# Six out projection products of the last part moved into the scan stage, x loaded in three pieces, two x_m products in decay banks

## The chip, the cores and the metric

The kernel runs on all eight cores of one Trainium2 chip, one image for each core. Each core has a matrix engine (PE, with its weight loads shown as PEld), VectorE (DVE), ScalarE (ACT), GpSimd (POOL) and SyncE (SP), which issues most of the DMAs. The metric is the device time of the slowest core in microseconds.

## The reference

`x` is [8, 384, 32, 32]: eight images of 384 channels and 1024 tokens. Two layers follow each other, each with a residual:

```
x = x + layer0(groupnorm(x))
x = x + layer1(groupnorm(x))

layer0: t = layernorm(tokens); xm, z = split(t @ in_proj.T)          # 384 -> 768 + 768
        xc = silu(causal conv of 3 taps over xm)
        dt, B, C = split(xc @ x_proj.T); dt = softplus(dt @ dt_proj.T + b)
        h[t] = exp(dt*A) * h[t-1] + dt*xc*B      # a scan over 1024 tokens, 768 x 16 states
        y = (sum over states of h*C + xc*D) * silu(z)
        t = y @ out_proj.T                                            # 768 -> 384
        t = gelu(t @ mlp_w1.T + b1) @ mlp_w2.T + b2                   # 384 -> 1536 -> 384
layer1: a router over 4 experts, relu MLPs 384 -> 384 -> 384 of every expert, weighted
```

## The kernel before

The 1024 tokens are cut into three parts ("units") of 256, 384 and 384 tokens. Channels lie on the 128 partitions: 384 are KC = 3 blocks, 768 are KD = 6 blocks, and the scan works on groups of G3 = 3 blocks. The program is one sequence of four blocks, and all engines meet between two of them.

**The prologue** is the block of lines 584 to 660. SP loads x in two halves (line 622), then the group matrix and eight small tensors. DVE takes the statistics of each half (line 598) and aggregates them. PE makes group means and variances (line 464), ACT the scale (lines 492, 494). ACT issues the loads of the weights, beginning with `w_in`, once the last piece of x is in (line 632 waits on `s_xs[HALVES - 1]`).

**The scan stage** is the next block, and has two streams on each engine: the scan's own operations, and the dense work around it. Scan operations: POOL makes v = dt·x·B (line 799), ACT the decays (line 868) into three PSUM banks `da`, DVE scans (line 907) from there, PE transposes 128 tokens of three scanned blocks into one of three `ht` banks (line 998, a "tile", written here T k.c for chunk c of state k), and ACT, POOL and DVE (line 976) sum them with C into `yy`. Dense work: the products named Y, Z, O, M1, M2, MU, VAR, XM, XP, CT and DT, in the hand written `ORDER`. They share the two remaining banks, `dense = psum[6:8]`, in turn (`place` modulo `NDB` = 2), and `bank_free` makes PE wait for the reader of the product that held the bank before. With unit n in the scan, the stage finishes unit n-1 (O, M1, M2: "post"), does Z and Y of unit n ("mid") and prepares unit n+1 (XM, XP, DT: "pre"). Work before the first scan is the same code with n = -1.

How the two streams of an engine are merged is written out as a string of bits per engine, `WEAVE`: function `woven` takes the next dense piece for a 1 and the next scan operation for a 0, and what is left over at the end. A dense piece on PE is one product step of K = 128.

XM j (line 1303) is three matmuls into a dense bank; ACT applies the last tap (line 1326) and DVE two more (line 1338); the next XM of the same bank waits for those two. ACT's silu follows (line 1299), then XP (line 1358), whose result ACT copies to `dbc` (line 1370); its B rows go through DRAM to all partitions, and the scan begins when the first of them land (line 785).

**The finish** (function `finish`) is the rest of layer 0 for the last unit: its gated y blocks 3 to 5 (PE line 1877, DVE line 1842, POOL line 1807), the out projection O of 18 matmul steps (line 1887; nine of them, over blocks 0 to 2, go first), then the MLP in split fp32 products (lines 1774 to 1776). ACT's program there is, in order: split the first three MLP weight chunks (line 1782, each when its DMA lands), wait for the gated blocks, issue eight DMAs for layer 1 (line 1819), make `t_hi` from the three O banks (line 1822), and so on. DVE makes `t_lo` from it (line 1849), and the MLP's first product waits for `t_lo`. **Layer 1** is the last block.

Of the kernel before, what the change touches and what calls it, by code (L numbers as in the profile page):

```python
# [26 lines left out]
P = 128  # L27
# [20 lines left out]
BIAS = (0, 2, 4, KD, 2 * KD)  # L48
BIAS_BEFORE, BIAS_AFTER = {("MU", 0): 0}, {("MU", 0): 1, ("VAR", 0): 2, ("DT", G3 - 1): 3}
# [18 lines left out]
WEAVE = {'pe': '111111111111111111111111111111111111111111000010010101010100100111001110011101011001110000111011010111001011101001011010110101011001011111001001001000010000000000100101100011111111000110100100011111111001011111000110001111000111111101011011100011110011011111001010010111010011111100101111000100101111100011100011100111101100110111001110100101111000111111100011111100110111110001111111000111111000111111100000000110001010101011100011110010110010111100011100011100011110010110001110001111001010001111000110001010010010100011100110100011100101110010111001110100101111000111110001111001011100011111000111001011100011111011111111', 'dve': '1111111111111111111111111010101000000100100000001000001011010010001100000110100011000000000000100000000100100001000010000001000001000000000000001010001100010000100100000000010000000000000000000011011000000000101010100000000000101101000000000000000100000000000000100000001000000000000001000000001010000000101000000001100101100000000000011000010010000100000000000100000000000000000000000000000000000000000000000000000000000000000000000000010000000000100000000000000001000000000001000000000000000110001111', 'act': '11111111111111111111110000000000010100000000001000000100000001000001001000000100001000000000100000001000000000000100000000000000010000000000010000001000000100000000010000000000000000000000000000010001000101100000100001000001000100000000000100100010000100010001000001000000010010000010000000010000000000100000000010000001000000000100000010000000000001000000000010000000010000000000000000000010010000011000000000000100100000010000000010000000010000000010000000000000001000000001000000001000000010000010000000000000000000100000', 'pool': '000000000100000000000000110000000000101000010010001000100000110010001100000000010000000000000000000000000010000000010000100000111000001001001000000000100100000010000000000000000000000000000000000000001111', 'sync': '1000001010001111011110101111101010101111111111'}  # L68
# [16 lines left out]

JOINED = (2, 1, 1)
# [69 lines left out]
APART = [{"M", "P"} <= set(KINDS[u.n][0]) for u in ALL]  # L156


def direct(key):

    return not (APART[key[0]] and key[2] == 0)


ADDS = [t for t in OF["P"] if direct(t) or "P" in KINDS[t[0]][0][:t[1] % NS]]
# [335 lines left out]
def layer0(nc, a, sem, psum, ident, st1, gn0, eps, x_d, b_d, big, vv, xn, consts, pres, tag):  # L500

    with ExitStack() as ctx, ExitStack() as scans:
# [32 lines left out]
        def under(width, name):  # L535
# [29 lines left out]
        st0 = xc[:, 1, 0, 0:KC * NB * HALVES * 6].rearrange(  # L565
            "p (k b h s) -> p k b h s", k=KC, b=NB, h=HALVES)
# [12 lines left out]
        s_xs = [sem(f"stat_x{i}") for i in range(HALVES)]  # L579
# [3 lines left out]
        with nc.Block() as block:  # L583
            @block.vector
            def _(eng):
# [9 lines left out]
                for h in range(HALVES):  # L595
                    eng.wait_ge(s_xs[h], 16)
                    for k in range(KC):
                        dv.add(eng.bn_stats(st0[:, k, 0, h, :], xn[:, k, 2 + h * T:2 + (h + 1) * T]))
# [124 lines left out]
        def bank(name, i):  # L723

            return dense[place[(name, i)] % NDB]
# [1738 lines left out]
```

## Time and profile before

| | us |
|---|---|
| median of 3 runs | 629.33 (628.59 to 630.37) |
| the profiled execution | 628.11 |
| span of its slowest core (core 1) | 624.1 |
| spans of the others | 612.9 to 623.8 |

| engine | busy us of 624.1 | share |
|---|---|---|
| PE | 520.2 | 83% |
| DVE | 477.0 | 76% |
| ACT | 405.2 | 65% |
| POOL | 326.5 | 52% |

On core 1 the first scan starts at 48.45 us, the last sums of the scan end at 441.7, the finish begins at 450.2 and layer 1 at 505.4. A share over the whole span says little here: POOL works only in the scan stage, and each stage has another engine that is nearly full. So the stages are read one by one: tables of busy time for stretches first, then the order of the instructions where one stage passes to the next.

### The profile page before, as it was taken

Reading aid. Unit: us, or ns where it says so; the run is one execution under the profiler, and the core shown is the slowest. Engines: PE = TensorE matmul, PEld = TensorE weight load, DVE = VectorE, ACT = ScalarE, POOL = GpSimd, SP = SyncE. Lnnn points to the kernel's source line nnn. Section 1 sums busy time; section 2 is a strip of 40 time slices with the busy share of each in tenths; the row PEclk is TensorE's granted clock in tenths of the full one; section 3 lists DMA queues with packets and bytes.
Section 4 is the critical chain, followed back from the end, with each engine's and each line's share of the span. In section 5 each row is a group of like instructions: output and inputs, shape, how many; then the busy total and the mean of one; then the engine's idle time right before and its main releaser. Section 6 shows DMA issues by size and latency. Waiting matters only on the chain. (4 is left out here: it accounts for less than half of the span.)

```text
span 624.1 us, 7658 instructions; the slowest of 8 cores (612.9 to 624.1 us)
## 1 busy us (share of the span) xinstructions
PE 520.2 (83%) x2431; PEld 376.7 (60%) x2431; DVE 477.0 (76%) x723; ACT 405.2 (65%) x768; POOL 326.5 (52%) x211
## 2 busy tenths in 40 slices
PE   5894787766678989889688877899899989999995
PEld 3772454443546555567465554556569867878784
DVE  4545798888899998999999988999533575695941
ACT  1386668887667989996676988995054655433430
POOL 0006477788878787789999986878310000000000
PEclk9995798985689999999789988999999999999998
DMA  7607300055001200214920100001189200200101
GB/s 176 216 15 72 50 0 1 16 105 136 1 1 32 69 26 7 75 49 97 189 57 2 50 27 25 27 25 52 36 246 358 74 1 1 68 2 10 42 0 55
DMA packets 18869, 38.86 MB, mean 62 GB/s; under 512 B 2989, under 2 KB 10733, under 8 KB 18438
## 3 DMA queue, kind: packets, MB, share of 16 engines
q1 hardware_dynamic: 16400, 29.06, 18.7%
q10 hardware_dynamic: 2422, 9.25, 4.4%
q8 instruction: 21, 0.34, 0.2%
q14 instruction: 26, 0.21, 0.1%
HBM read 36.65 MB, written 1.65 MB: 61 GB/s over the span
## 5 line engine op out<-in xcount | busy, mean ns | idle before, releaser
L799 POOL TENSOR_TENSOR vv<-big,bb 128x1152 f32<-128x1152 f32 (+1 forms) x95 | 224.0, 2366 | 4.8 <-DMA bb<-b_rows 4.6
L907 DVE TENSOR_TENSOR_SCAN hh<-bank,hl,vv 128x384 f32<-128x384 f32 x192 | 188.6, 1004 | 6.0 <-ACT bank L868 3.0
L998 PE MATMUL bank<-ident,hh 128*128 128x128 f32 x768 | 137.9, 306 | 57.7 <-DVE hh L907 48.0
L868 ACT ACTIVATE bank<-big,a_neg 128x384 f32<-128x384 f32 (+2 forms) x288 | 148.9, 539 | 38.5 <-DVE hh L907 38.2
L998 PEld LDWEIGHTS bank<-ident,hh 128*128 128x128 f32 x768 | 100.8, 155 | 118.1 <-DVE hh L907 67.1
L976 DVE SCALAR_TENSOR_TENSOR yy<-bank,ct,yy 128x384 f32<-128x384 f32 x162 | 97.3, 603 | 20.4 <-PE bank L998 19.0
L963 POOL TENSOR_TENSOR yy<-yy,big 128x384 f32<-128x384 f32 x60 | 60.0, 1000 | 41.8 <-ACT big L950 41.5
L907 DVE TENSOR_TENSOR_SCAN hh<-bank,vv 128x512 f32<-128x512 f32 x48 | 57.7, 1211 | 10.1 <-POOL vv L799 4.6
L1173 PE MATMUL bank<-big,wring 128*128 128x256 f32 (+1 forms) x144 | 47.4, 448 | 7.2 <-ACT big L1128 3.7
L950 ACT ACTIVATE big<-bank,ct 128x384 f32<-128x384 f32 x76 | 43.0, 566 | 5.1 <-PE bank L998 5.1
L1202 PE MATMUL bank<-hid,wring 128*128 128x256 f32 (+1 forms) x144 | 41.8, 435 | 0.0
L1112 PE MATMUL bank<-xn,w_in 128*128 128x384 f32 (+1 forms) x108 | 37.2, 471 | 2.3 <-ACT hid L1185 1.9
L1310 PE MATMUL bank<-xn,w_in 128*128 128x386 f32 (+1 forms) x108 | 35.0, 460 | 2.2 <-DVE xc L1338 1.5
L1173 PEld LDWEIGHTS bank<-big,wring 128*128 128x128 f32 x144 | 24.7, 194 | 16.9 <-ACT big L1128 4.8
L1202 PEld LDWEIGHTS bank<-hid,wring 128*128 128x128 f32 x144 | 26.1, 190 | 9.7 <-DVE xn L1212 0.8
L1998 PE MATMUL bank<-hb_hi,we_hi 128*128 128x512 f32 x72 | 28.2, 391 | 1.8 <-DVE hb_lo L2121 1.8
L1998 PE MATMUL bank<-xg_hi,we_hi 128*128 128x512 f32 x72 | 28.4, 395 | 1.3 <-DVE xg_lo L2028 1.3
L963 POOL TENSOR_TENSOR yq<-yq,big 128x384 f32<-128x384 f32 x16 | 16.0, 1000 | 24.8 <-ACT big L950 24.8
L1032 ACT ACT_TABLE_LOAD x22 | 28.2, 1283 | 0.4
L2000 PE MATMUL bank<-xg_hi,we_lo 128*128 128x512 f32 x72 | 28.1, 390 | 0.0
L1999 PE MATMUL bank<-xg_lo,we_hi 128*128 128x512 f32 x72 | 28.0, 389 | 0.0
L2000 PE MATMUL bank<-hb_hi,we_lo 128*128 128x512 f32 x72 | 28.0, 389 | 0.0
(206 smaller groups left out, 870.7 us busy)
## 6 DMA issues: line engine op xcount, KB each, us to landing
wring<-in_w_m SPq DMA_DIRECT2D x24, 384.0 KB, 3.3
bb<-b_rows SPq DMA_DIRECT2D x6, 768.0 KB, 13.2
w_raw<-in_w_m SPq DMA_DIRECT2D x12, 384.0 KB, 5.8
big<-in_w_in ACTq DMA_DIRECT2D x2, 1152.0 KB, 10.6
big<-in_w1e ACTq DMA_DIRECT2D x1, 2304.0 KB, 17.1
big<-in_w2e ACTq DMA_DIRECT2D x1, 2304.0 KB, 22.8
xn<-in_x SPq DMA_DIRECT2D x2, 768.0 KB, 7.4
bb<-b_rows SPq DMA_DIRECT2D x3, 512.0 KB, 12.4
```

The source lines that it names most:

```text
L799: product = eng.tensor_tensor(vs_of(u, G3 * k, G3), wu[:, js, 0:u.T], bb[:, n:n + 1, 0:u.T].to_broadcast([P, G3, u.T]), ALU.mult)
L868: e_da.inc_by(eng.activation(da_of(u, t)[:, whole:], dt[:, j, whole:u.T], ACT.Exp, scale=a_neg[:, j, n:n + 1]))
L907: e_scan.inc_by(eng.tensor_tensor_scan(hh[:, ht0:ht0 + width], da[scan_no(u, t) % NDA][:, 0:width], vv[:, vt0:vt0 + width], first, ALU.mul ...
L950: t_sc.inc_by(eng.activation(ys[:, i % NYS, :], ht_of(key)[:, 0:G3 * P], ACT.Copy, scale=c_col(u, c, n)), key)
L963: t_ad.inc_by(eng.tensor_tensor(y, y, ys[:, i % NYS, :], ALU.add), key)
L976: t_mac.inc_by(eng.scalar_tensor_tensor(out=y, in0=ht_of(key)[:, 0:G3 * P], scalar=c_col(u, c, n), in1=y, op0=ALU.mult, op1=ALU.add), key)
L998: ins = eng.transpose(ht_of(key)[:, i * P:(i + 1) * P], hh_of(u, G3 * k + i, 1)[:, 0, c * P:(c + 1) * P], ident[:, :])
L1112: ins = eng.matmul(out[:, q, :], w_in[:, k, DI + j * P:DI + (j + 1) * P], xn[:, k, w.xcols], start=(k == 0), stop=(k == KC - 1))
L1173: ins = eng.matmul(out[:, q, :], w[:, m % 2, k, :], tt[:, k, 0:u.T], start=(k == 0), stop=(k == KC - 1))
L1202: ins = eng.matmul(bank("M2", m)[:, 0:u.T], w[:, k % HH, :], hid[:, k, 0:u.T], start=(k == 0), stop=(k == KH - 1))
L1998: eng.matmul(bank, w[0], hi, start=start, stop=False)
L2000: return eng.matmul(bank, w[1], hi, start=False, stop=stop)
```

## The change

- `PIECES`: x is loaded and its statistics are taken in pieces of 512, 256 and 256 tokens instead of two of 512. ACT's weight loads wait for the last piece, as before.
- `xm_stage`: for the first unit XM2 and XM3 go to `da[0]` and `da[1]`, the decay banks that no scan uses yet, without a wait, and XM4 and XM5 take the dense banks of XM0 and XM1.
- `early_out_pe`: six of the nine O steps of the last unit that need only the blocks 0 to 2 (those for output blocks 0 and 1) are issued at the end of PE's dense stream in the scan stage, into the two dense banks, with `stop=False`. The finish goes on accumulating in these banks, so its O banks are now `psum[6:8]` and `psum[3]`, and its MLP banks shift. PE waits there for the last reader of each dense bank and for the gates of Y0 to Y2.
- `APART` becomes an index of the chunk instead of a flag. With the `KINDS` at hand it is 0 for unit 0 and None for the others, so every test on it gives what it gave.
- All five strings of `WEAVE` are new. Their effect, worked out from `woven`: for most scan operations the number of dense pieces ahead of them changes by 0 to 2, by up to 4 or 5 in three places (T 10 and T 15 to 18 of unit 0, T 5 of unit 1). Before the last unit's T 25.0 it is 329 in both. From there PE's order is:

```
before: T25 x3, Y2, 4 M2.0, T26 x3, 4 M2.0, T27.0 T27.1, 1, T27.2, 3 M2.0, T28 x3, 5 M2.1, T29 x3,
        3, T30.0 T30.1, 1, T30.2, 3 M2.1, T31 x3, 12 M2.2
after:  T25.0 T25.1, Y2, T25.2, 5 M2.0, T26.0 T26.1, 1, T26.2, 3, T27.0 T27.1, 3 M2.0, T27.2, 2 M2.1,
        T28.0 T28.1, 1, T28.2, 3, T29 x3, 6 M2.1, T30 x3, 4 M2.2, T31.0 T31.1, 8 M2.2, T31.2, 6 O steps
```

On POOL the gates of Y0 to Y2 of the last unit come ahead of its last two additions instead of behind them. On ACT, Z3, M1.9, Z5 and M1.11 of the last unit's stage come one to two decays earlier.

```diff
+EARLY_OUT = 2
+PIECES = ((0, 512), (512, 256), (768, 256))
...
-                for h in range(HALVES):
+                for h, (t0, length) in enumerate(PIECES):
                     eng.wait_ge(s_xs[h], 16)
                     for k in range(KC):
-                        dv.add(eng.bn_stats(st0[:, k, 0, h, :], xn[:, k, 2 + h * T:2 + (h + 1) * T]))
+                        dv.add(eng.bn_stats(st0[:, k, 0, h, :], xn[:, k, 2 + t0:2 + t0 + length]))
...
-                for h in range(HALVES):
-                    eng.dma_start(xn[:, :, 2 + h * T:2 + (h + 1) * T], x_d[0, :, :, h * T:(h + 1) * T])\
-                       .then_inc(s_xs[h], 16)
+                for h, (t0, length) in enumerate(PIECES):
+                    eng.dma_start(xn[:, :, 2 + t0:2 + t0 + length],
+                                  x_d[0, :, :, t0:t0 + length]).then_inc(s_xs[h], 16)
...
-                eng.wait_ge(s_xs[HALVES - 1], 16)
+                eng.wait_ge(s_xs[-1], 16)
...
             def xm_stage(j):
+                out = da[j - 2] if v.n == 0 and j in (2, 3) else bank("XM", j)
                 def pe(eng):
                     if j == 0 and v.n == 0:
                         eng.wait_ge(s_scaled, 1)
-                    bank_free(eng, units, "XM", j)
+                    if v.n == 0 and j > 3:
+                        assert bank("XM", j) is bank("XM", j - 4)
+                        e_cv.wait(eng, v, 2 * (j - 4) + 1)
+                    elif not (v.n == 0 and j > 1):
+                        bank_free(eng, units, "XM", j)
...
+        def early_out_pe(eng, units):
+            u = ALL[NU - 1]
+            for m in range(EARLY_OUT):
+                kind, _, _, (event, at) = [s for q, s in enumerate(order)
+                                           if q % NDB == m and s[0] in units][-1]
+                event.wait(eng, units[kind], at)
+                for k in range(G3):
+                    e_gt.wait(eng, u, holds("Y", k))
+                    eng.matmul(dense[m][:, 0:u.T], w_out[:, k, m * P:(m + 1) * P],
+                               xc[:, u.par, k, 0:u.T], start=(k == 0), stop=False)
+                    yield
...
+            if name == "pe":
+                yield from early_out_pe(eng, units)
...
-    y_bank, o_bank = psum[0:G3], psum[G3:G3 + KC]
-    m_bank = psum[G3 + KC:] + psum[0:G3]
+    y_bank, o_bank = psum[0:G3], psum[G3 + KC:] + psum[G3:G3 + KC - EARLY_OUT]
+    m_bank = psum[G3 + KC - EARLY_OUT:G3 + KC] + psum[0:G3]
...
             for ks in (range(G3), range(G3, KD)):
-                for m in range(KC):
+                for m in range(EARLY_OUT if ks[0] == 0 else 0, KC):
```

## Rows read from the trace of the kernel before

**Rows 1.** The spans and granted clocks of the cores.
```profile
core 1: 624.1 us, clock 0.934
...
core 5: 623.8 us, clock 0.938
```

**Rows 2.** Busy time by stretch, core 1: stretch, its length, PE, PEld, DVE, ACT, POOL, clock, DMA.
```profile
400.00:440.00 40.00, 37.43 (x170) 23.66 (x169) 38.85 (x52) 29.32 (x48) 31.76 (x19) 1.00 0.12 40
```

**Rows 3.** Timeline of core 1, PE, from 410: start, us, operation, idle before it.
```profile
410.40 0.91 PE L1173 MATMUL bank<-big,wring 128*128 128x384 f32 x2 [0.88 <-ACT big L1128]
...
435.93 0.66 PE L998 MATMUL bank<-ident,hh 128*128 128x128 f32 x4 [0.65 <-DVE hh L907]
...
440.69 8.01 PE L1202 MATMUL bank<-hid,wring 128*128 128x384 f32 x24
450.27 1.17 PE L1877 MATMUL bank<-ident,yy 128*128 128x128 f32 x9 [1.57 <-PEq L1702]
...
451.28 11.78 PE L1887 MATMUL bank<-xc,w_out 128*128 128x384 f32 x36
...
505.40 0.88 PE L2327 MATMUL bank<-vv,ident 128*128 128x384 f32 x2 [0.71 <-PEq L1792]
```

**Rows 4.** Timeline of core 1, from XM to `dbc`.
```profile
29.47 2.88 PE L1310 MATMUL bank<-xn,w_in 128*128 128x258 f32 x12 [0.97 <-DVE xc L1338]
...
32.83 2.88 PE L1310 MATMUL bank<-xn,w_in 128*128 128x258 f32 x12 [0.48 <-DVE xc L1338]
...
37.73 0.42 ACT L1299 ACTIVATE xc<-xc 128x256 f32<-128x256 f32 x1 [0.22 <-DVE xc L1338]
38.16 1.28 ACT L1032 ACT_TABLE_LOAD   x1
39.77 0.38 ACT L1370 ACTIVATE dbc<-bank 56x256 f32<-56x256 f32 x1 [0.32 <-PE bank L1358]
```

**Rows 5.** Timeline of core 1, ACT (and its DMA issues, ACTq), then PE, in the finish.
```profile
457.75 0.36 ACTq L1819 DMA_DIRECT2D vv<-in_group  x1
...
461.73 0.64 ACTq L1819 DMA_DIRECT2D big<-in_w2e  x1
462.42 1.25 ACT L1822 ACTIVATE t_hi<-bank 128x384 fp32r<-128x384 f32 x3 [3.83 <-issue]
...
463.64 0.41 PE L1774 MATMUL bank<-t_hi,w_hi 128*128 128x384 f32 x1 [0.58 <-DVE t_lo L1849]
```

**Rows 6.** Timeline of core 1, head of the prologue: start, us, operation, idle before.
```profile
9.69 1.88 DVE L598 BATCH_NORM_STATS2 xc<-xn 128x6 f32<-128x512 f32 x3 [0.75 <-DMA xn<-in_x]
...
12.07 1.81 PEld L464 LDWEIGHTS bank<-xc,hid 128*128 128x128 f32 x14 [0.59 <-DMA hid<-in_group]
...
17.88 1.58 ACT L1229 ACTIVATE xn<-xn,gn 128x256 f32<-128x256 f32 x3 [0.53 <-PEq L583]
...
18.58 1.60 PE L1540 MATMUL bank<-ln_b,big 128*128 128x128 f32 x12 [0.97 <-DMA big<-in_w_in]
...
20.02 1.46 PE L1240 MATMUL bank<-xn,eps 128*128 128x256 f32 x6
```

**Rows 7.** Busy time by stretch on core 5, just after the first MLP product of the finish.
```profile
464.00:468.00 4.00, 4.00 (x16) 4.00 (x16) 1.52 (x2) 2.39 (x3) 0.00 (x0) 0.58 0.91 268
```

**Rows 8.** Timeline of core 1, DVE at the end of the scan stage.
```profile
448.74 0.62 DVE L1212 SCALAR_TENSOR_TENSOR xn<-bank,b,xn 128x384 f32<-128x384 f32 x1 [6.58 <-PE bank L1202]
449.39 0.56 DVE L1217 BATCH_NORM_STATS2 st<-xn 128x6 f32<-128x384 f32 x1
```

**Rows 9.** Timeline of core 4, ACT's first `t_hi`, whose finish begins at 439.86.
```profile
450.84 0.87 ACT L1822 ACTIVATE t_hi<-bank 128x384 fp32r<-128x384 f32 x2 [3.24 <-PE bank L1887]
```

**Rows 10.** Timeline of core 5, PE: the first MLP product of the finish, layer 1's first.
```profile
463.22 0.41 PE L1774 MATMUL bank<-t_hi,w_hi 128*128 128x384 f32 x1 [2.37 <-DVE t_lo L1849]
...
504.48 0.88 PE L2327 MATMUL bank<-vv,ident 128*128 128x384 f32 x2 [0.71 <-PEq L1792]
```

**Rows 11.** Waits of PE on core 1 from 464 to 506: total us, times, longest.
```profile
PE bank L1774 <- DVE w_lo L1786: 1.5, 2, 1.0
```

More of the change, by code:

```diff
@@ L155 @@
 OF = {which: [t for t in TILES if kind(ALL[t[0]], t[1], t[2]) == which] for which in "IMPA"}
-APART = [{"M", "P"} <= set(KINDS[u.n][0]) for u in ALL]
+APART = [next((c for c, kinds in enumerate(KINDS[u.n]) if {"M", "P"} <= set(kinds)), None)
+         for u in ALL]
 def direct(key):
-    return not (APART[key[0]] and key[2] == 0)
-ADDS = [t for t in OF["P"] if direct(t) or "P" in KINDS[t[0]][0][:t[1] % NS]]
+    return key[2] != APART[key[0]]
+ADDS = [t for t in OF["P"] if direct(t) or "P" in KINDS[t[0]][t[2]][:t[1] % NS]]
 GROUPS = [(u.n, g) for u in ALL for g in range(NG)]
@@ L564, in layer0 @@
             "p (k c) -> p k c", k=KC)
-        st0 = xc[:, 1, 0, 0:KC * NB * HALVES * 6].rearrange(
-            "p (k b h s) -> p k b h s", k=KC, b=NB, h=HALVES)
+        st0 = xc[:, 1, 0, 0:KC * NB * len(PIECES) * 6].rearrange(
+            "p (k b h s) -> p k b h s", k=KC, b=NB, h=len(PIECES))
         mv0 = xc[:, 1, 1, 0:KC * NB * 2].rearrange("p (k b s) -> p k b s", k=KC, b=NB)
@@ L578, in layer0 @@
         s_small, s_group, s_big = sem("small"), sem("group"), sem("big")
-        s_xs = [sem(f"stat_x{i}") for i in range(HALVES)]
+        s_xs = [sem(f"stat_x{i}") for i in range(len(PIECES))]
         s_in, s_inz, s_wout = sem("w_in_loaded"), sem("w_in_z_loaded"), sem("w_out_loaded")
@@ L1072, in pe @@
                             y = bank("Y", s)[:, q * u.T + c * P:q * u.T + (c + 1) * P]
-                            if c or not APART[u.n]:
+                            if c != APART[u.n]:
                                 ins = eng.transpose(y, yy[:, c, j * P:(j + 1) * P], ident[:, :])
@@ L1309, in pe @@
                             e_xh.wait(eng, v, k)
-                        ins = eng.matmul(bank("XM", j)[:, 0:2 + v.T], w_in[:, k, j * P:(j + 1) * P],
+                        ins = eng.matmul(out[:, 0:2 + v.T], w_in[:, k, j * P:(j + 1) * P],
                                          xn[:, k, v.t0:v.t0 + 2 + v.T], start=(k == 0),
@@ L1322, in act @@
                     e_xm.wait(eng, v, j)
-                    ps, y = bank("XM", j), xc[:, v.par, j, 0:v.T]
+                    ps, y = out, xc[:, v.par, j, 0:v.T]
                     if v.n == 0:
@@ L1333, in dve @@
                     e_xe.wait(eng, v, j)
-                    ps, y, w = bank("XM", j), xc[:, v.par, j, 0:v.T], conv_w[:, j, :]
+                    ps, y, w = out, xc[:, v.par, j, 0:v.T], conv_w[:, j, :]
                     for tap in range(2):
@@ L1875, in _ @@
                     y = y_bank[j - G3][:, c * P:(c + 1) * P]
-                    if c or not APART[u.n]:
+                    if c != APART[u.n]:
                         mm = eng.transpose(y, yy[:, c, j * P:(j + 1) * P], ident[:, :])
```

2 lines of the change are left out of this document (1 added, 1 removed).

## The prediction

> **What bounds the kernel now.** I read the spans of the cores first, then busy time by stretch, then the timelines at the three places that the change touches. The slowest cores are 1 and 5 [rows 1], and I follow core 1. In the scan stage DVE is the full engine, 38.85 of the 40 us before 440 [rows 2]. At its end PE takes over: from 405 us PE works with almost no gap (37.43 of 40 busy), and when DVE is done, twelve matmul steps of M2.2 are left and run alone, 8.01 us [rows 3]. So from about 415 us to the end of O the path is PE's own queue. In the prologue the path runs from DMA landings over PE's XM products, XP and `dbc` to the B rows, on which the first scan waits; the XM rows there show PE standing for DVE's taps [rows 4]. In the finish PE is full during O (18 steps in 11.78 us, so 0.655 us each [rows 3]), but it isn't alone. ACT's eight DMA issues end at 462.37 and `t_hi` starts at 462.42, with "issue" named as what held it, and PE's first MLP product waits for `t_lo` at 463.64 [rows 5]. PE's O, over at 451.28 + 11.78 = 463.06, and ACT's queue arrive there together.
>
> **x in three pieces.** The last statistics shrink from 512 to 256 columns. The row has 1.88 us for three of 512 [rows 6]; by width alone they would take 0.94, so up to 0.9 us is saved after the last landing. It has two covers. The means' product starts at 12.07, and what ends its wait is the landing of the group matrix [rows 6], which the statistics don't move. And PE's bias products of `w_in` stand ahead of MU: they start when `w_in` lands, 18.58, and MU runs when they are through, 20.02, while the normalised x (17.88 + 1.58 = 19.46) has been there for 0.56 us [rows 6]. `w_in` is asked for when the last piece of x is in, and the bytes ahead of that are the same. A third DMA issue on SP delays the group matrix and the eight small loads by some 0.5 us at most, less than that slack. I take 0; bounds -0.9 (both covers gone) and +0.5.
>
> **XM2 and XM3 in decay banks.** PE waited 0.97 and 0.48 us for DVE's taps ahead of XM2 and XM4 [rows 4]. Both waits go: XM0's taps are done long before PE comes to XM4. PE reaches XP 1.45 us earlier. What is late next is ACT: its silu of block 5 ends at 38.15 and a table load of 1.28 us stands between it and the copy to `dbc`, so that is free at 39.44 now, 0.33 us before the copy starts [rows 4]. ACT's taps and its other table load, ahead of the first silu, take in part of the gain as well: with XM5 1.45 us earlier, DVE's taps of block 5 and the silu behind them end some 0.9 us earlier than now. The copy then starts when the table is in: 39.44 - 0.88 = 38.56, against 39.77. That is -1.2 us (bounds -1.45, PE's whole gain, and -0.9). Everything behind it hangs on the landing of the B rows and shifts with it.
>
> **Order within the stage, up to T 25.** The counts of dense pieces return to the same 329 before T 25.0, and DVE is full there, so mostly nothing moves. One wait that did hold up the path is 0.88 us of PE for the silu of Z4 and Z5 [rows 3]; after it DVE stood too. ACT does that silu earlier in the new order. I take -0.6, with bounds -2.5 and +2.5: the strings differ all over the stage, and one more or one less stretch at half clock of the kind of core 5 is worth (1 - 0.58) x 4 = 1.7 us [rows 7].
>
> **The PE queue from T 25 to the finish.** The six O steps stand behind the last tile, not inside the stage. They add 6 x 0.655 = 3.93 us to a queue in which PE is already the bound. Against that: (1) four M2.2 steps and more are pulled ahead of T 30 and T 31, so that PE no longer waits for DVE: 0.65 [rows 3] and two waits under 0.25, -1.0 in all. (2) The first product of M2.1 and the first early O step now follow their bank's reader with one tile between, 0.39 us by the nine transposes of L1877 in 1.17 [rows 3], and that reader (DVE L1212) takes 0.62 us [rows 8]: twice 0.3, +0.6. Behind PE in this wait stand only the O steps themselves. (3) Today PE stands 1.57 us [rows 3] while DVE makes its last sum and statistics (until 449.95 [rows 8]) and the engines meet; afterwards that is hidden behind the O steps and only about 0.3 us of meeting is left: -1.3. POOL's gates move ahead of two additions, into POOL's idle time, and cost nothing as long as DVE's Y2 is early. Sum: 3.9 - 1.0 + 0.6 - 1.3 = +2.2 us for the beginning of the finish (bounds +1.2 and +3.5).
>
> **The finish.** O shrinks to twelve steps, -3.93 us, and ends at 12.8 - 3.9 = 8.9 us behind the finish's beginning (463.06 - 450.27 = 12.8 now). But ACT can't start `t_hi` before 462.42 - 450.27 = 12.15 us behind it: its chain is three weight DMAs and their splits, then eight issues from 457.75 to 462.37 [rows 5], and none of that begins before the engines have met. The change doesn't touch it. So the MLP starts 13.4 us behind the meeting, as now, PE stands idle for 4.5 us instead of 0.58, and the 3.93 us are worth 0. Core 4 has the earliest `t_hi` of all eight, 450.84 - 439.86 = 11.0 us [rows 9], still behind 8.9.
>
> **The clock after that idle stretch.** Core 5 shows it already: after 2.37 us without work PE starts the MLP, and its mean granted clock over the next 4 us is 0.58 [rows 7], so for most of them it was at 1.2 of 2.4 GHz, 1.7 us lost. Even so it reaches layer 1 after 504.48 - 463.22 = 41.3 us, core 1 at full clock after 505.40 - 463.64 = 41.8 [rows 3, 10]. The loss goes into later waits for weights, 1.5 us of PE on core 1 [rows 11]. I take +0.2.
>
> The Trainium skill, in "TensorE: Matmul & The Clock Gate", section "HAM oscillation — how this bites in real kernels", says that waits between groups of products let TensorE fall back, so that the next group runs at half rate. Core 5's rows agree, and the rule speaks against a change that makes a gap of 4.5 us; by it alone the sum would be about 1.5 us higher.
>
> **The sum.** 0 - 1.2 - 0.6 + 2.2 + 0 + 0.2 = +0.6 us. The profiled execution took 628.11 (span 624.1 and 4.0 around it), which gives 628.7. The median before is 629.33, 1.22 above that execution; on its scale it is 629.9.
>
> **Rivals.**
> - *O's saving comes through.* ACT would have to be free some 9 us into the finish. Then M1 starts 3.9 us earlier: 629.9 - 3.9 = 626.0. Against it speak the rows of both core 1 and core 4. 7%.
> - *The new order pays through the whole stage.* DVE idles now and then, mostly on tiles that PE brings late, and the prologue gives 1.2 us for certain. With 2.5 us instead of 0.6, or a stretch at half clock less: 629.9 - 2.5 = 627.4 or a little under. 18%.
> - *Slower: the gap in the finish costs PE's clock beyond what later waits take in.* Two stretches like core 5's, 3.4 us lost, less 1.5 of waits [rows 7, 11], so +1.9 in place of +0.2: 631.6. It decides when PE is still at half clock at the weights' landing, that is with over 1.5 us lost. For it: the gap is nearly twice core 5's. Against: core 5 lost nothing in the end. 12%.
> - *Slower: the new order costs.* The scan tiles of unit 0 (T 15 to 18, with up to four more dense steps ahead) come late, and one stretch at half clock is added: 629.9 + 1.9 = 631.8. 10%.
> - That the change doesn't do what it says: the six products are made before the finish but not under the scan. This is in my sum.
>
> My forecast has 53%, with a range of its own of 628.2 to 631.2. The wide range takes in the second rival and the two slower ones: 627.0 to 632.2. About 0.3% (1.9 us) is what a measurement of this kernel can tell from no change, so faster means under 627.4: the first rival, and most of the second, 23%; slower means above 631.2, 22% from the last two; the rest, 55%, is within.
>
> **What would show it.** Right, if in the new profile (a) the first scan starts 1.2 us earlier and MU still follows the landing of `w_in`; (b) between T 31 and the finish PE runs M2.2 and six steps without a gap above 0.5 us, and the finish begins at about 450.5; (c) `t_hi` still starts at once behind ACT's last DMA issue, 12 us into the finish, with PE idle for 4 to 5 us ahead of L1774; (d) the clock falls in the first MLP products and PE's waits for `w_lo` shrink. Wrong, if ACT's `t_hi` waits for PE as before, if the last early O step ends before DVE's last sum, or if the stage's length changes by more than 1.5 us ahead of T 25.

## The result and the profile after

The changed kernel took 632.05 us (median of 15 runs), the kernel before 627.67 us (15 runs). The ratio is 1.005, 95% interval 1.0027 to 1.0072, so some 3.1 us (1.7 to 4.5) slower. The forecast was 629.9 us and "within 0.3%"; the time is in the range of 627.0 to 632.2, and the direction is slower. The profiled execution took 631.42 us, with a span of 629.8. The ratio is taken between executions, and its 3.1 us are not the 632.05 - 629.9 = 2.15 us by which the forecast time was missed: the kernel before was 1.7 us faster in these 15 runs than the 629.33 from which I had counted. In some executions the cores of a die were granted 0.81 of TensorE's clock, in a stretch or throughout; those with a die slow throughout are left out of the ratios and of the means over executions, while the stage table takes each profiled execution as it is.

The spans and granted clocks after, which answer to [rows 1]. The slowest core is now core 4:

```profile
core 0: 625.3 us, clock 0.925
core 1: 620.2 us, clock 0.927
...
core 4: 629.8 us, clock 0.916
```

Timeline of core 4 after, TensorE at the end of the scan stage and in the finish (start, us, operation, idle before it and what ended it); it answers to [rows 3] and the last line of [rows 5]:

```profile
446.57 4.14 PE L1587 MATMUL bank<-xc,w_out 128*128 128x384 f32 x12 [0.38 <-DVE xn L1215]
451.00 1.17 PE L1901 MATMUL bank<-ident,yy 128*128 128x128 f32 x9 [0.30 <-PEq L1726]
452.01 7.99 PE L1911 MATMUL bank<-xc,w_out 128*128 128x384 f32 x24
464.20 0.66 PE L1798 MATMUL bank<-t_hi,w_hi 128*128 128x384 f32 x1 [4.20 <-DVE t_lo L1873]
```

The six early steps are the first line. O in the finish is 7.99 us in place of 11.78, and then TensorE stands for 4.20 us. Why, is on ScalarE, which answers to [rows 5]:

```profile
458.56 0.36 ACTq L1843 DMA_DIRECT2D vv<-in_group  x1
...
462.33 0.59 ACTq L1843 DMA_DIRECT2D big<-in_w2e  x1
462.97 1.25 ACT L1846 ACTIVATE t_hi<-bank 128x384 fp32r<-128x384 f32 x3 [3.57 <-issue]
```

The gap of 3.57 us ahead of `t_hi` is taken up by the issues. `t_hi` comes right behind the last DMA issue, 462.97 - 451.00 = 11.97 us into the finish, and all three of it in a row, since O had long been done.

Busy time by stretch, core 4 after, from the idle gap on (stretch, its length, PE, PEld, DVE, ACT, POOL, granted clock, DMA share, GB/s):

```profile
460.00:464.00 4.00, 0.00 (x1) 0.00 (x0) 0.90 (x3) 1.03 (x3) 0.00 (x0) 0.81 0.97 277
464.00:466.00 2.00, 1.80 (x6) 1.83 (x7) 1.94 (x4) 1.98 (x3) 0.00 (x0) 0.50 0.46 140
466.00:468.00 2.00, 2.00 (x8) 2.00 (x7) 0.00 (x0) 0.80 (x2) 0.00 (x0) 0.50 0.98 329
...
476.00:480.00 4.00, 4.00 (x22) 4.00 (x21) 1.12 (x2) 1.11 (x2) 0.00 (x0) 0.81 1.03 386
```

The granted clock is 0.50 when the MLP begins. It was 1.00 there on seven of the eight cores before. The 0.81 at 476 is neither of the two levels; it shows again in the prologue of this execution, where the 36 instructions of XM take 8.07 us on core 0 and 9.25 us on core 4:

```profile
25.40 9.25 PE L1319 MATMUL bank<-xn,w_in 128*128 128x258 f32 x36
```

All that, stage by stage. The table is worked out from the timelines: each number is the mean over the eight cores of the time between two rows. "Y" is the first transpose of the finish, "add" VectorE's last addition. "Y2" is the first transpose of the last unit's Y2 in the scan stage. The columns behind "after" are experiments, told below; each leaves out one part of the change or two.

| stage, us | before | after | old order, no early steps (e_prologue) | old order, early (e_oldweave) | new order, no early steps (e_noearly) |
|---|---|---|---|---|---|
| first XM to `dbc` | 14.12 | 13.53 | 12.80 | 12.80 | 12.80 |
| first scan to Y | 397.17 | 399.16 | 397.74 | 400.79 | 396.28 |
| of it, Y2 to Y | 33.64 | 36.38 | 33.64 | 37.21 | 33.32 |
| of it, last sum of y to Y | 8.59 | 3.38 | 8.59 | 12.16 | 0.33 |
| Y to the end of O | 12.79 | 9.06 | 13.23 | 9.00 | 13.08 |
| Y to M1 | 13.33 | 13.21 | 13.18 | 12.79 | 13.25 |
| M1 to layer 1 | 41.15 | 43.43 | 41.36 | 42.15 | 41.36 |
| last add to the end of the span | 5.96 | 8.46 | 5.88 | 8.45 | 5.91 |
| mean span | 618.51 | 624.73 | 617.52 | 623.19 | 616.69 |

A single core's "first scan to Y" spreads from 393 to 403 us, so the means of that row carry about 1 us of doubt; the two rows under it don't, they are the same on all cores to 0.02 us. The new order has one tile (T 25.2, 0.33 us) behind Y2 that the old one has ahead of it. The 43.43 of after holds stretches at 0.81, and so do the finishes of e_prologue, e_noearly and e_oldweave in part. Two numbers were not in my sum: 2.5 us behind the last addition, where no engine computes, and 2.3 us between M1 and layer 1, where I had +0.2. My theories when I began: A, ScalarE's issues hold the MLP, so the early steps save nothing and cost TensorE time; B, the gap costs the MLP 2 us through the clock; D and E, the order costs or pays; and that the tail comes with the early steps or with the length of the program.

### The profile page after: what moved, and what is told of

Same layout as the page of the kernel before. It is cut to its first block and busy times, and to the rows that moved or that the text cites. A ratio compares the mean times of both kernels' runs of the same rounds, so it can differ in the third digit from the quotient of the medians.

```text
span 629.8 us, 7664 instructions; the slowest of 8 cores (620.2 to 629.8 us)
## 1 busy us (share of the span) xinstructions
PE 524.1 (83%) x2431; PEld 385.4 (61%) x2431; DVE 477.4 (76%) x726; ACT 405.1 (64%) x768; POOL 326.5 (52%) x211
## 3 DMA queue, kind: packets, MB, share of 16 engines
q10 hardware_dynamic: 2422, 9.25, 4.4%
## 5 line engine op out<-in xcount | busy, mean ns | idle before, releaser
L2023 PE MATMUL bank<-hb_lo,we_hi 128*128 128x512 f32 x72 | 28.0, 389 | 0.0
```

The lines of the kernel that those rows point to most:

```text
L2023: eng.matmul(bank, w[0], lo, start=False, stop=False)
```

## The experiments

**One part at a time.** e_noearly takes out the early steps and keeps the rest of the change:

```diff
-EARLY_OUT = 2
+EARLY_OUT = 0
...
-    y_bank, o_bank = psum[0:G3], psum[G3 + KC:] + psum[G3:G3 + KC - EARLY_OUT]
-    m_bank = psum[G3 + KC - EARLY_OUT:G3 + KC] + psum[0:G3]
+    y_bank, o_bank = psum[0:G3], psum[G3:G3 + KC]
+    m_bank = psum[G3 + KC:] + psum[0:G3]
```

> The changed kernel with the six out projection products back in the finish (EARLY_OUT = 0, the finish's banks as before); its order of the other work, its prologue and everything else stay. Theory A (ScalarE's eight DMA issues hold `t_hi`, so the early products bring the finish nothing and only cost TensorE time ahead of it): from the first scan to the finish 0.5 to 2 us shorter than in the changed kernel, from the finish's Y to M1 still 13.2 to 13.4 us, the products of O done some 12.7 us after Y in place of 9.0; TensorE idles less there, so the half clock at the head of the MLP is gone and Y to layer 1 falls by about 2 us. Span 2.5 to 4 us below the changed kernel's. Rival B (the early products are free, the added time is in the order and the code): the first two differences are under 0.3 us, and the span stays within 1 us of the changed kernel's. The 2.5 us more that the program takes behind VectorE's last add stays (8.3 to 8.6 us) if it comes from another part, and falls to 6 if it comes with these products.

625.24 us against 627.63 before, ratio 0.998 (0.9949 to 1.0011), and the column of the table. Theory A holds, its sizes in part: M1 is still 13.25 us behind Y and O ends 13.1 us behind it, but it is 2.9 us less up to Y where A had 0.5 to 2, and of the 2.1 us less in the MLP most is the 0.81 of the other profile, as a_same shows below. The tail, the time behind the last addition, fell as well, to 5.91. TensorE at the end of its scan stage, core 4:

```profile
440.06 0.49 PE L1001 MATMUL bank<-ident,hh 128*128 128x128 f32 x3
442.32 1.17 PE L1901 MATMUL bank<-ident,yy 128*128 128x128 f32 x9 [1.77 <-PEq L1726]
443.32 11.92 PE L1911 MATMUL bank<-xc,w_out 128*128 128x384 f32 x36
```

Set beside the rows of after, this is the whole price of the early steps: 4.14 us of products and 0.38 of waiting for the bank's reader come in, the wait of 1.77 us for the other engines shrinks to 0.30. 4.14 + 0.38 - 1.47 = 3.05 us, and the table's row has the same, 3.38 - 0.33.

e_oldweave is the changed kernel with the old order strings; the six steps are appended to TensorE's.

```diff
-WEAVE = {'pe': (new string), ...}
+WEAVE = {'pe': (string of before) + '111111', 'dve': (string of before), ...}
```

> The changed kernel with the written-out order of the kernel before (the early products' six steps put behind it, at the end of TensorE's list). Theory D (the new order itself costs time up to the finish): first scan to finish falls from 399.2 to about 398.5 or less, although the six products now stand last on TensorE (6 x 0.2 us or more). Rival E (the new order is what hides these products): it rises to 399.5 to 401. In both the finish and what is behind it stay as in the changed kernel.

630.82 us, ratio 1.0062 (1.0041 to 1.0082). Rival E is right: 400.8 us to Y, 1.6 more than in the changed kernel. With the early steps or without them the new order saves 1.6 and 1.5 us (400.79 - 399.16, 397.74 - 396.28), each within that row's doubt. The row from Y2 to Y is sharper: the early steps cost 37.21 - 33.64 = 3.57 us in the old order and 36.38 - 33.32 = 3.06 in the new one, so the new order hides 0.5 us of them. Counted without tile T 25.2, it saves 0.65 us behind Y2 by itself and 1.16 with the early steps. Ahead of Y2 it saves another 0.65 us, with about 0.5 of doubt: first scan to Y2 is 363.7 us in the mean of the three traces with the old order and 362.8 in the eleven with the new one, and 0.33 of that is the tile. What saves it there isn't shown. It isn't the silu's wait of my prediction: that wait, 0.88 us, is gone, but TensorE now waits 1.30 us for ScalarE's reading of a tile at the same place, on all cores. Core 4 after, this wait, the first transpose of Y2, and the first product of M2.1 behind its bank's reader:

```profile
409.65 1.21 PE L1001 MATMUL bank<-ident,hh 128*128 128x128 f32 x6 [1.30 <-ACT big L953]
...
414.64 0.49 PE L1077 MATMUL bank<-ident,yy 128*128 128x128 f32 x3
...
426.04 1.56 PE L1205 MATMUL bank<-hid,wring 128*128 128x384 f32 x4 [0.47 <-DVE xn L1215]
```

e_prologue puts the change's first two parts alone into the kernel before:

```diff
+PIECES = ((0, 512), (512, 256), (768, 256))
-                for h in range(HALVES):
+                for h, (t0, length) in enumerate(PIECES):
...
+                out = da[j - 2] if v.n == 0 and j in (2, 3) else bank("XM", j)
```

> The kernel before with the prologue's part of the change alone: x in three pieces, and the two x_m stages in decay banks. Theory F (the x_m part saves its 1.2 to 1.4 us wherever the clock is full, the pieces nothing): from the first x_m product to dbc 12.8 us at full clock in place of 14.1, some 13.6 to 13.9 on cores where the granted clock shows 0.81 there, and the whole between 0.5 and 1.3 us below the kernel before. Rival G (the scan stage gives it back, since what bounds it is not the start): the first scan starts earlier by this much and the finish does not; within 0.3 us. The time behind VectorE's last add stays at 6.0 us if the order and early products make it 8.5, and rises if any change of the program's length does.

627.34 us, ratio 0.9977 (0.9947 to 1.0006). XM to `dbc` is 12.80 us on all cores: the two stages save 1.3 us. XM begins at 24.80 us in the mean, before at 24.89: the pieces of x move nothing that can be seen, though the starts spread over 2.7 us between cores and would hide half a microsecond. The 1.3 us arrive at the end: the mean span of the eight cores is 617.9 us over ten executions and 619.6 over 33 of the kernel before on the same chip, 1.6 less (1.1 to 2.1). The tail is 5.88, so the prologue's part doesn't bring the 8.5.

**What holds the finish.** e_sploads moves ScalarE's eight DMA issues to SyncE, between its loads of the MLP's weights:

```diff
             for q in range(CHUNKS):
+                if q == RAW:
+                    eng.wait_ge(s_gated, KD - G3)
+                    for tile, src in late[:-2]:
+                        eng.dma_start(tile, src).then_inc(s_consts, 16)
+                if q == 2 * RAW:
+                    for tile, src in late[-2:]:
+                        eng.dma_start(tile, src).then_inc(s_consts, 16)
...
         def _(eng):
-            eng.wait_ge(s_gated, KD - G3)
-            for tile, src in late:
-                eng.dma_start(tile, src).then_inc(s_consts, 16)
```

> The changed kernel with ScalarE's eight late DMA issues of the finish moved to SyncE's queue (six behind the fourth weight chunk's place, two behind the seventh). Theory A (the issues hold `t_hi`): `t_hi` starts within 0.3 us of the first product of O that is complete, some 8 to 9.5 us after Y in place of 11.7 to 12.5, M1 some 10.5 us after Y in place of 13.2; TensorE idles under 2 us, and the clock at the head of the MLP stays full, which gives another 2 us: 3 to 5 us below the changed kernel. Rival C (the transfers were only hidden there: on SyncE they hold the weight chunks, and M1 waits for `w_lo`): Y to M1 falls by under 1 us or the MLP becomes longer by what was won; within 1 us of the changed kernel, or above it.

628.66 us, ratio 1.001 (0.9984 to 1.0035). Both were half right. `t_hi` starts 8.5 us behind Y in place of 12.0 and M1 10.2 in place of 13.2, as A has it: the issues do hold `t_hi`. But M1 to layer 1 is 44.6 us, and Y to layer 1 is 54.8: the kernel before, with M1 3 us later, has 54.5. What took the saving back, is among TensorE's waits in the MLP of core 1 (total us, times, longest):

```profile
PE bank L1798 <- DVE w_lo L1810: 2.9, 2, 2.0
PE bank L1798 <- ACT hid_tmp L1856: 1.0, 1, 1.0
```

and the splits on ScalarE, same core:

```profile
457.28 0.85 ACT L1806 ACTIVATE w_hi<-w_raw 128x768 fp32r<-128x768 f32 x1 [5.94 <-DMA w_raw<-in_w_m]
461.51 0.83 ACT L1806 ACTIVATE w_hi<-w_raw 128x768 fp32r<-128x768 f32 x1
464.30 0.83 ACT L1806 ACTIVATE w_hi<-w_raw 128x768 fp32r<-128x768 f32 x1
```

The fourth chunk lands at 457.28, and until then ScalarE stands for 5.94 us with the first gelu and the next splits queued behind it. TensorE's waits for `hid_tmp` and `w_lo` fit that. On core 1 of the kernel before the same split ran at 463.54, right behind `t_hi` and without a wait, 13.3 us behind Y; here it is 15.5 us behind. SyncE issues the fourth chunk at 449.09, behind the six small loads (445.99 to 448.68). How much of the lateness is this order and how much the sharing of the DMA engines, was not tried apart, and neither was the plainest rival: the eight issues left on ScalarE, but behind `t_hi`.

**The clock in the gap.** e_warm fills TensorE's gap with products that nobody reads:

```diff
                     if ks[-1] == KD - 1:
                         mm.then_inc(s_o, 1)
+            for _ in range(5):
+                eng.matmul(m_bank[0][:, 0:C], ident[:, :], w_out[:, 0, 0:C], start=True, stop=True)
```

> The changed kernel with five unread matmuls of 384 columns put behind O in the finish, where TensorE idles 4 us for `t_lo` (a product of this width takes some 0.64 us there, so five are 3.2 us). Theory B (that idle gap is what drops the clock to 0.50 for the first 5 us of the MLP): the clock stays at 1.00 or 0.81 there, M1 starts within 0.3 us of the changed kernel's place (13.2 us after Y), and M1 to layer 1 falls from 43.4 to 41 to 41.5 us. Rival R (the clock falls for another reason, as the load of the whole die, or the MLP waits for its weights): M1 to layer 1 stays above 42.5 us. Ten more instructions of TensorE's program also move its end, so the tail of this run may be 5.9 or 8.5 us and is not counted.

629.76 us, ratio 1.0 (0.9973 to 1.0028). The timeline and the windows of core 7, with the five products at L1916:

```profile
448.86 7.99 PE L1911 MATMUL bank<-xc,w_out 128*128 128x384 f32 x24
456.68 3.39 PE L1916 MATMUL bank<-w_out,ident 128*128 128x384 f32 x10
460.52 0.41 PE L1798 MATMUL bank<-t_hi,w_hi 128*128 128x384 f32 x1 [0.45 <-DVE t_lo L1873]
```

```profile
460.00:464.00 4.00, 3.55 (x21) 3.51 (x21) 2.47 (x5) 3.78 (x7) 0.00 (x0) 1.00 0.80 228
464.00:468.00 4.00, 4.00 (x25) 4.00 (x24) 2.43 (x4) 3.68 (x7) 0.00 (x0) 1.00 0.99 344
480.00:484.00 4.00, 2.60 (x15) 2.28 (x14) 0.68 (x1) 1.54 (x2) 0.00 (x0) 1.00 0.56 206
```

The clock is 1.00 from the first product on, on seven cores (core 2 still had a gap of over 3 us, and 0.50). So the gap is what drops it, and theory B's cause is shown. Its price is not: M1 to layer 1 took 41.96 us in the mean, between B's and R's numbers, and 41.81 in a_cut below, which has the gap and the clock of 0.50 and, but for the five products, executes the same. The window at 480 says where the gained time went: TensorE is busy for 2.60 of 4 us there. Its waits, first core 7 of e_warm, then core 6 of a_cut:

```profile
PE bank L1798 <- DVE w_lo L1810: 2.2, 2, 1.7
```

```profile
PE bank L1798 <- DVE t_lo L1873: 3.1, 1, 3.1
PE bank L2351 <- PEq L1816: 0.7, 1, 0.7
```

With the slow start there is no wait for `w_lo` (at most 0.2 us on any core of a_cut), with the fast one it is 2.2 us here and 0.7 to 2.2 on the seven cores without a gap. So what the slow start costs TensorE, the fast one gives to waits for the weights.

**The tail.** Between e_noearly and the changed kernel TensorE's program differs in the place and banks of the six steps and in length by two wait instructions in each of its two copies (one for the core's own image, one, with `tag` set, in a branch that isn't taken): 4362 and 4366 instructions. a_cut changes only the second copy, by leaving out seven unread products there (2 and 5):

```diff
-            for _ in range(2):
+            for _ in range(0 if tag else 2):
                 eng.matmul(m_bank[0][:, 0:C], ident[:, :], w_out[:, 0, 0:C], start=True, stop=True)
...
-            for _ in range(times):
+            for _ in range(0 if tag else times):
```

> The changed kernel with the unread matmuls of the finish (2) and of layer 1's gate (5) left out in the copy for a missing image alone, so that nothing that executes is changed; TensorE's program has 4359 instructions in place of 4366. Theory P: the tail behind VectorE's last add falls from 8.5 to about 5.9 us, the stages before it stay, and the median falls by some 2.5 us to 629 to 630. Rival Q: the tail stays at 8.2 to 9.1 us and the median at 632.

627.67 us against 629.83, ratio 0.9971 (0.9948 to 0.9994). The tail is 5.86 us on average and 5.8 to 6.1 on the eight cores. Not one executed instruction is different. The windows behind the last addition, first the changed kernel's core 4 (addition over at 621.6, end at 629.8), then a_cut's (619.6, 625.5):

```profile
621.00:623.00 2.00, 0.00 (x0) 0.00 (x0) 0.56 (x1) 0.00 (x0) 0.00 (x0) 0.98 0.30 120
623.00:625.00 2.00, 0.00 (x0) 0.00 (x0) 0.00 (x0) 0.00 (x0) 0.00 (x0) 0.50 0.16 49
625.00:627.00 2.00, 0.00 (x0) 0.00 (x0) 0.00 (x0) 0.00 (x0) 0.00 (x0) 0.50 0.00 0
627.00:629.00 2.00, 0.00 (x0) 0.00 (x0) 0.00 (x0) 0.00 (x0) 0.00 (x0) 0.50 0.08 20
```

```profile
619.00:621.00 2.00, 0.00 (x0) 0.00 (x0) 0.64 (x1) 0.00 (x0) 0.00 (x0) 1.00 0.30 120
621.00:623.00 2.00, 0.00 (x0) 0.00 (x0) 0.00 (x0) 0.00 (x0) 0.00 (x0) 0.85 0.20 64
623.00:625.00 2.00, 0.00 (x0) 0.00 (x0) 0.00 (x0) 0.00 (x0) 0.00 (x0) 0.50 0.00 0
625.00:627.00 2.00, 0.00 (x0) 0.00 (x0) 0.00 (x0) 0.00 (x0) 0.00 (x0) 0.50 0.08 20
```

The stores land, then nothing moves, and in the window that begins 5.4 us behind the addition both have a small transfer. The trace lists it under the queues q8 and q14 with the kind "instruction", and no instruction of the kernel issues it. a_cut's span ends in this window, the changed kernel's 2.3 us later. What stands between is on TensorE's queue alone. The last instructions of the program (PEld's queue is TensorE's; first and last start are the last two numbers), first the changed kernel's core 4, then a_cut's:

```profile
L248 DVEq EVENT_SEMAPHORE  x1: 21/21/21, 627.4 to 627.4; - x1
L248 PEldq EVENT_SEMAPHORE  x1: 51/51/51, 629.7 to 629.7; - x1
```

```profile
L248 DVEq EVENT_SEMAPHORE  x1: 21/21/21, 625.5 to 625.5; - x1
L248 PEldq EVENT_SEMAPHORE  x1: 51/51/51, 625.5 to 625.5; - x1
```

The other four engines are through 5.7 to 6.2 us behind the addition in both; in the changed kernel only TensorE's last instruction comes 2.3 us later (up to 2.9 on its other cores), behind the transfers of the kind "instruction". That it waits for its own instruction to arrive, is what these rows suggest; no row names the wait. n_pad tries the same from the other side, e_noearly with four more unread products in the untaken copy:

```diff
-            for _ in range(2):
+            for _ in range(6 if tag else 2):
```

> The kernel without early products (e_noearly), with four unread matmuls added in the finish's copy for a missing image, which stands in a branch that is not taken: nothing that executes is changed, but TensorE's program has 4366 instructions ahead of its end in place of 4362, as many as the changed kernel's. Theory P (the 2.5 us more behind VectorE's last add come from where TensorE's last branch lands in the program, not from work): that tail is 8.2 to 9.1 us in place of 5.9, every stage before it as in e_noearly, and the whole 2.5 us longer, at 627 to 628. Rival Q (it comes from the early products themselves or the banks they use): the tail stays at 5.9.

The tail is 5.94 us, so rival Q's number came, and theory P as I had put it is wrong: 4366 instructions alone don't do it. Its median of four runs, 632.36 us (from 624.72 to 650.04), says nothing.

The end has a second part. The device time is longer than the longest span, and by how much is on record for every execution. It falls into three groups with the tail:

| kernels | tail on the cores, us | device time less longest span, us |
|---|---|---|
| before, e_prologue, e_noearly, n_sploads, n_pool | 5.6 to 6.3 | 2.9 to 4.0 |
| after, a_same, e_sploads, e_oldweave | 8.1 to 9.1 | 1.6 to 1.7 |
| a_cut, a_cut2, e_warm, n_pad, c_pool | 5.7 to 6.4 | 1.75 to 1.9 |

So the changed kernel's end is 2.5 us longer in the span and some 1.9 shorter around it (median 1.6 us against 3.5), +0.6 in the time that counts. a_cut has the short tail and the small rest, some 1.8 us less than the kernel before. And n_pad's four products that never run did change something: 1.8 us around the span in all four executions, where e_noearly has 3.1 to 4.0. What the time around the span is made of, no trace shows.

What is left of P: a_cut shows that the 2.5 us of the span hang on how the program lies, not on what executes; the three programs with two more waits in each copy and nothing else new in TensorE's list have them (after, e_sploads, e_oldweave: 8.46, 8.65, 8.45), and the others (4359 to 4376 instructions) don't. Which boundary it is, stays open.

a_same is the changed kernel once more, a_cut2 is a_cut, both without an edit and on one chip.

> The changed kernel, unedited, to stand on the same chip as a_cut2. Theory P (the program's placement costs 2.5 us at the end, whatever the run): tail 8.2 to 9.1 us on all cores, and the median 2 to 3 us above a_cut2's. Rival S (the tail of the changed kernel's own profile was an accident of that execution): tail 5.9 us and a median within 1 us of a_cut2's. Where the granted clock shows no 0.81 in this execution, M1 to layer 1 is 41.5 to 42.5 us in place of 43.4.

> The kernel of a_cut again, beside the changed kernel on the same chip: only unread matmuls of the copy that is not taken are left out. Theory P: tail 5.7 to 6.1 us, the median 2 to 3 us below a_same's. Rival S: no difference. What is left against the kernel before is then the work itself: XM -1.3, scan stage +2 to +2.5, finish to layer 1 +0.5 to +0.8.

The tail is 8.2 to 8.8 us on all cores of the first and 5.7 to 6.4 on those of the second, so it is no accident of one execution. a_same's ratio to the kernel before is 1.0016 (0.997 to 1.0061). There is no ratio for a_cut2, and the medians of 642.96 and 642.62 us don't tell the two kernels apart, so that the 2.5 us are shown in the spans alone. On the cores 2 to 7 of a_same, without 0.81, M1 to layer 1 is 41.55 us in the mean, as in a_cut. So some 1.6 us of the 43.43 in the changed kernel's first profile were the 0.81 of that execution.

**A version to keep.** n_sploads is e_noearly with the edit of e_sploads.

> The kernel without early products (e_noearly) with ScalarE's eight late DMA issues moved to SyncE. Theory A (with O's 27 products in the finish TensorE is as late as `t_hi` is, so neither holds the other by much): O still ends 12.8 us after Y, M1 starts 0.2 to 0.5 us earlier than in e_noearly, at the end of O, and the MLP begins at 1.00 or 0.81; the span 0 to 0.5 us shorter. Rival C (the weight chunks then come late, as M1 waited 2.9 us for `w_lo` in e_sploads): M1 to layer 1 rises by 1 us or more, and the kernel is no faster than e_noearly. If the former, this is the version to keep.

626.19 us against 629.83, ratio 0.9945 (0.9912 to 0.9977). This is the lowest ratio of all, and its interval lies below 1: the prologue's two parts and the new order, no early steps, issues on SyncE. M1 starts 12.41 us behind Y, 0.84 earlier than in e_noearly, though Y to layer 1 is 54.5 and 54.6 us in the two profiles and `w_lo` takes 3.1 us of core 7:

```profile
PE bank L1798 <- DVE w_lo L1810: 3.1, 2, 2.4
```

Nor is it shown to be ahead of e_noearly: the intervals overlap, and the mean span over all cores is 2.5 us below the kernel before's here and 2.4 us below in e_noearly. So the issues on SyncE bring nothing that can be told. n_pool and c_pool put the eight issues on GpSimd, behind its gates, in e_noearly and in a_cut:

```diff
                                   ALU.mult).then_inc(s_gated, 1)
+            eng.wait_ge(s_gated, KD - G3)
+            for tile, src in late:
+                eng.dma_start(tile, src).then_inc(s_consts, 16)
```

> The kernel without early products (e_noearly), with ScalarE's eight late DMA issues moved to GpSimd, which has nothing left to do behind its gating products. Theory T (the finish has two limits in a row, `t_hi` behind these issues and the third triple of weight chunks some 22 us into the MLP; SyncE's queue must stay free for the second): `t_hi` starts some 9 us after Y, M1 12.3 to 12.4 us after Y at the end of O, M1 to layer 1 41 to 42 us, Y to layer 1 53.5 to 54 us against 54.6 in e_noearly: 0.5 to 1 us faster than e_noearly and level with or ahead of n_sploads. Rival: the transfers take the DMA engines from the chunks wherever they are issued, and Y to layer 1 stays at 54.5 us.

> The kernel of a_cut (early products, no cost of placement) with the eight DMA issues on GpSimd, the form in which the early products would pay in the finish if anything could make them. Theory T: M1 some 10 us after Y, but then a wait for `w_lo` of 2 to 4 us in the MLP, so Y to layer 1 falls from 55.3 only to 54 to 54.5 us, and the 2.9 us that the early products cost ahead of Y are not won back: 1 to 3 us slower than n_pool. Rival A (the DMA issues were all that held the saving): Y to layer 1 is 51.5 to 52.5 us, and the kernel is level with n_pool.

c_pool took 634.67 us, ratio 1.0091 (1.0065 to 1.0117); n_pool took 646.33 us, without a ratio. Both theories fail in size. `t_hi` starts 8.4 us behind Y in c_pool, as soon as O allows, and M1 to layer 1 is 52.7 us in c_pool and 51.0 on the undisturbed cores of n_pool, 10 us more. The MLP starves, core 2 of c_pool:

```profile
PE bank L1798 <- DVE w_lo L1810: 6.1, 2, 5.2
PE bank L1798 <- ACT hid_tmp L1852: 1.1, 1, 1.1
```

```profile
446.00:458.00 12.00, 11.57 (x51) 8.56 (x50) 4.27 (x6) 3.78 (x6) 5.91 (x10) 1.00 0.98 313
458.00:470.00 12.00, 5.88 (x31) 4.95 (x30) 4.15 (x6) 7.75 (x13) 0.00 (x0) 0.94 1.00 363
```

The DMA engines are full for these 24 us at 313 and 363 GB/s: two expert matrices of 2304 KB share them with twelve chunks of 384 KB, and TensorE is busy for 5.88 of 12 us. The queues of the two kernels over 440 to 504 us (packets, MB, share), c_pool first, a_cut second:

```profile
q1 hardware_dynamic: 2128, 5.31, 25.4%
q0 software_dynamic: 592, 5.39, 24.5%
```

```profile
q1 hardware_dynamic: 2128, 5.31, 25.0%
q10 hardware_dynamic: 1152, 5.39, 21.6%
```

The same bytes go out in half as many packets from GpSimd, 9.1 KB each against 4.7, beside chunks in packets of 2.5. The Trainium skill, in "DMA: Bandwidth & Descriptors", section "Queues, rings and completion order", says that a DMA engine takes turns between its queues by whole packets; by that rule the queue with larger packets gets more of it. The rows agree in direction; that it is the cause was not tried on its own.

## Why the prediction was right and where it was wrong

- **x in pieces, 0.** Right as far as can be seen: e_prologue starts XM at the same time as the kernel before.
- **XM in decay banks, -1.2.** Right in size: -1.3 wherever the clock was full. The path was not quite mine: the silu of block 5 ends 1.25 us earlier and not 0.9, and then `dbc` doesn't start when the table is in but 0.25 us later, when XP is through, as on core 0 after:

```profile
37.52 1.28 ACT L1035 ACT_TABLE_LOAD   x1
39.05 0.38 ACT L1379 ACTIVATE dbc<-bank 56x256 f32<-56x256 f32 x1 [0.25 <-PE bank L1367]
```

  In the mean of the execution profiled for the changed kernel it was only 0.6, by the 0.81 in XM.
- **Order up to T 25, -0.6.** The number came, -0.65, by luck as far as its reason goes: the silu's wait of 0.88 us is gone, but one of 1.30 us for another reading of ScalarE's stands in its place. What saves the time is open.
- **The PE queue to the finish, +2.2.** 36.38 - 0.33 - 33.64 = +2.4. The products are 4.14 (3.9 forecast), the two bank waits 0.47 and 0.38 (0.6), the meeting -1.27 (-1.3), and of the waits for VectorE's scans 0.81 us (0.16 and 0.65) becomes 0.15 (-1.0 forecast, -0.66). These parts add up to +3.1, so some 0.65 us of saving lies in no wait that I can name.
- **O's saving, 0.** Right, by the reason given: `t_hi` behind the last DMA issue, M1 13.2 us behind Y. Incomplete, though. With those issues gone the saving still doesn't come, since the chunks' landing is next and the DMA engines are full (e_sploads 54.8, c_pool 62.8 us from Y to layer 1). My rival "O's saving comes through" wanted only ScalarE free, and would have been wrong even then.
- **The clock, +0.2.** The first step that missed in size. The gap drops the clock on all eight cores, as (d) of my signs says, and waits for `w_lo` vanish. M1 to layer 1 rises from 41.15 to 41.8 in a_cut: +0.65, not 0.2, and far from the 1.9 of the rival. One execution's mean can be off by half a microsecond (n_pad, at full clock and without the gap, has 40.63). Filling the gap brings nothing, so it isn't shown that even this is the clock's.
- **The end of the program, not in the sum: +0.6.** I took the span behind the last addition as given and "4.0 around it" as fixed. Neither is: +2.5 us and -1.9 us. They were part of none of my terms, bounds or rivals, and what is left of them is as large as the whole forecast of +0.6.

With measured sizes the sum is -1.3 - 0.65 + 2.4 + 0.65 + 0.6 = +1.7 us. It fits a_same, +1.0 (-1.9 to +3.8), and is at the lower edge of what the first comparison has, +3.1 (1.7 to 4.5). What may be the rest there are the stretches at 0.81: in the profiled execution they cost 0.7 us in XM and 1.6 in the MLP, a_same, the same program on another chip, has none in XM, and its mean span over its executions is 622.5 us against 625.7. Why the first chip had them, isn't shown. For a_cut the sum is +1.1 ahead of the end and 1.8 less around the span, -0.7, where -1.8 (-3.3 to -0.4) was measured; its mean span is in fact 1.6 us above the kernel before's.

So the direction was right, and the main terms were, but that the time lies in the range was luck. The forecast change was +0.6 us; the measured +3.1 is more than 632.2 - 629.33 = +2.9, the most that the range leaves above its own starting point. It came to lie inside because the kernel before was measured 1.7 us faster than the three runs that I had counted from.

## What to carry to other kernels

Work taken off an engine pays only as far as the next limit, and there may be a third behind the second: undo the hold you see, and look at whether the stage's end moves or only its start. Here it was TensorE's O, then ScalarE's DMA issues, then the bytes of the weights; and moving six products ahead of the meeting cost 3 us for certain where TensorE was already the bound. Read the end of the program, too, both the span behind the last computed row and the device time around the span: programs that execute the same differed by 2.5 us in the one (a_cut) and by 1.6 in the other (n_pad), and a change should be judged with both taken out. And count from a time that is as well measured as the result will be. A gap that halves TensorE's clock costs little where the products after it would have waited for data.

## What the runs showed that I had not expected

- Seven unread products left out of a branch that is never taken shorten the span's end from 8.5 to 5.9 us on all cores. It is TensorE's last instruction alone that comes later in the one program, while the trace has transfers of the kind "instruction". Four more such products, in n_pad, left the tail as it was and took some 1.6 us off the time around the span.
- The same eight DMAs issued from GpSimd in place of ScalarE made the MLP 10 us longer, with 592 packets in place of 1152.
- A granted clock of 0.81, neither 1.2 nor 2.4 GHz, made XM 9.25 us in place of 8.07. The Trainium skill, in "TensorE: Matmul & The Clock Gate", section "Part 1: The HAM clock gate (the "warmup" mystery)", has 13/16 of the clock for a whole die when three of its cores run dense matmuls. The number agrees; in the kernel of a_cut, with the same matmuls on all cores, the MLP's products ran, behind the slow start, once at 1.00 and once, on one die, at 0.81, so that condition alone doesn't decide it here.
